# A decoder layer's attention stage: the first score tile of each batch is computed one round later, and the order of three engines changes around it

**Profile.** How to read it: one execution, slowest core, us unless ns; L and a number is a source line. 1 busy time by engine, 2 the same in 40 slices (tenths; PEclk the granted TensorE clock), 3 DMA queues, 4 the chain that set the end, 5 groups by cost and what they waited for, 6 DMA issues and landing times. The chain is left out here.

```text
span 3420.3 us, 48961 instructions
## 1 busy us (share of the span) xinstructions
PE 3139.9 (92%) x13398; PEld 1891.3 (55%) x13399; DVE 2486.1 (73%) x4326; ACT 970.8 (28%) x2134; POOL 1948.1 (57%) x1967
## 2 busy tenths in 40 slices
PE   7999969999999999999949999999959999999992
PEld 6888834444444444444426666666636666666661
DVE  5888879999999999999938999999843223223226
ACT  5888830000000000000016666565521111111111
POOL 4566678888888888888834555555532222222220
PEclk9999989999999999999969999999979999999996
DMA  4555431111111111111032333333322223223236
GB/s 120 172 175 184 166 137 59 58 49 49 49 54 71 49 49 49 51 68 49 31 114 76 107 107 95 101 104 113 98 90 43 45 45 46 45 45 46 45 46 204
DMA packets 248174, 282.59 MB, mean 83 GB/s; under 512 B 71488, under 2 KB 225600, under 8 KB 244032
## 3 DMA queue, kind: packets, MB, share of 16 engines
q1 hardware_dynamic: 200640, 222.12, 20.6%
q0 software_dynamic: 25728, 34.75, 6.0%
q10 hardware_dynamic: 21760, 25.17, 2.2%
HBM read 153.64 MB, written 128.33 MB: 82 GB/s over the span
## 5 line engine op out<-in xcount | busy, mean ns | idle before, releaser
L790 POOL TENSOR_TENSOR sc_z<-sc_ou,sc_coef 128x512 f32<-128x512 f32 x510 | 538.1, 1055 | 187.7 <-DVE sc_ou L806 187.7
L856 PE MATMUL sc_state<-sc_z,nident 128*128 128x512 f32 x1020 | 544.5, 615 | 41.1 <-POOL sc_z L790 40.5
L1785 POOL DMA_INDIRECT x_d<-e_y,e_to x136 | 212.0, 1559 | 597.2 <-ACT e_y L1766 575.4
L769 POOL TENSOR_TENSOR sc_x<-sc_coef 128x512 f32<-128x512 f32 x512 | 540.1, 1055 | 9.9 <-DMA sc_coef<-coef_d 9.9
L856 PE MATMUL sc_state<-sc_x,ident 128*128 128x512 f32 x1024 | 525.0, 595 | 18.8 <-POOL sc_x L769 18.5
L806 DVE TENSOR_REDUCE sc_ou<-sc_prod 128x64 f32<-128x1024 f32 x510 | 486.7, 954 | 17.5
L1800 DVE COPY e_h_t<-e_ht_p 128x512 f32<-128x512 f32 x136 | 94.0, 691 | 418.4 <-PE e_ht_p L1731 418.4
L856 PEld LDWEIGHTS sc_state<-sc_z,nident 128*128 128x128 f32 x1020 | 174.1, 188 | 359.4 <-POOL sc_z L790 291.0
L907 ACT COPY sc_ou<-sc_o_p 128x128 f32<-128x128 f32 x64 | 13.9, 269 | 1258.7 <-PE sc_o_p L861 1258.7
L839 DVE TENSOR_TENSOR sc_prod<-sc_state,sc_coef 128x1024 f32<-128x1024 f32 x256 | 312.7, 1221 | 48.9 <-DMA o_d<-sc_ou 16.7
L861 PEld LDWEIGHTS sc_o_p<-sc_r_prod,ident 128*128 128x128 f32 x1024 | 194.5, 190 | 212.4 <-issue 208.4
(11 more groups left out here) (246 smaller groups left out, 5479.0 us busy)
## 6 DMA issues: line engine op xcount, KB each, us to landing
coef_d<-coef SPq DMA_DIRECT2D x64, 768.0 KB, 4.4
sc_coef<-coef_d SPq DMA_DIRECT2D x32, 1536.0 KB, 6.1
e_x<-xs_d SPq DMA_DIRECT2D x136, 128.0 KB, 2.0
bg_in<-bg_d SPq DMA_DIRECT2D x32, 512.0 KB, 3.9
m_send_row<-x_d SPq DMA_DIRECT2D x64, 256.0 KB, 3.1
x_in<-in_x_dram SPq DMA_DIRECT2D x32, 256.0 KB, 5.2
bg_d<-gate SPq DMA_DIRECT2D x64, 128.0 KB, 1.7
bg_d<-bonus SPq DMA_DIRECT2D x64, 128.0 KB, 3.9
```

The costliest lines, as they stand in the source:

```text
L769: ins = pool.tensor_tensor(wide(x[:, r % 2, h]), by_i(coef[:, slot(r, V_)].rearrange("p (h f i) -> p h f i", h=HQ, f=2)[:, :, h]), by_j(co ...
L790: pool.tensor_tensor(wide(z[:, h]), by_i(ou[:, U_AT, :, h]), by_j(coef[:, slot(r, B_)]), ALU.mult).then_inc(z_ok[h], 1)
L856: return pe.matmul(state[h][:], weights[:], src, start=start, stop=True, skip_group_check=True)
L1785: pool.indirect_dma_start(x2_d, bass.IndirectOffsetOnAxis(to[:, m, 0:1], 0), y[:, s], None, compute_op=ALU.add).then_inc(added, 16)
```

**Starting point.**

- time, median of 3: 3422.42 us (3421.83 to 3427.51)
- profiled execution, its time and its span: 3421.83 us, 3420.3 us
- VectorE, TensorE, GpSimd busy, 1900 to 2100 us of the span: 181.51, 186.33, 112.56 us of 200
- rounds of `attend` in 1850 to 2250 us (70 shifts, four a round): 17.5, so 22.9 us each
- one `shift` on VectorE: its reduce and its subtract, mean: 1.15 + 1.16 us
- transpose of zz or x2 on TensorE, four of them: 0.65 us
- mu and oc on VectorE: 0.68 and 0.69 us
- the router's choice of the second expert (`choose_second`, even rounds only), from its first instruction to the next work: 2.1 us
- normalise of x1 on VectorE, two instructions: 0.73 us
- VectorE waiting for scores, 1900 to 2350 us, in total: 3.9 us, 9 times, 0.4 us at most
- TensorE waiting for zz, the same stretch, in total: 8.4 us, 10 times, 1.5 us at most
- granted TensorE clock in 1900 to 2350 us: 1.00

**Computes.**

```python
o_flat = ((o - mu) * rsqrt(var + EPS)).reshape(Bn, Tn, C) * gn_weight + gn_bias   # per head: oc, rs, zz
y1 = (o_flat + bonus) * g @ W_o                                                   # bonus and g: bg_in
x1 = layernorm(x + y1)
scores = einsum('bhqd,bhkd->bhqk', qh, kh) * scale       # qh from x1, kh and vh from ctx
attn = softmax(scores)                                   # shift = subtract the row's maximum
x2 = layernorm(x1 + (einsum(attn, vh) @ Wo + bo))
router_logits = x2 @ moe_router                          # then top 2 of 8
```

**Change tried.** On TensorE `scores(0)` of a batch moves from the end of one round to the start of the next, behind the transposes of x2 and zz; x2's transpose moves to the front of the round; `scores(1)` moves behind the output projection, and `scores(2)` behind the transpose of the context, with a wait for the router's logits of the round before. `turn_probs` of the second half is then one call. On VectorE `shift(0)` moves from the end of one round to the next one, between mu and oc, and `shift(3)` moves ahead of the multiply that makes zz. On ScalarE the second `exp` moves behind the copies of the logits.

```diff
--- before.py
+++ after.py
@@ -1193,20 +1193,22 @@
                     return pe.matmul(cols, ones[:], seen[:, 0:GT].rearrange("p n e -> p (n e)"), start=False, stop=True)
 
                 def round_(j, par, i, g, a, b, c, r, m):
+                    if r:
+                        wait(pe, "x2", j - 3)
+                        turn(c_p, x2).then_inc(S["x2t"], 1)
                     if a:
                         wait(pe, "z", j)
                         wait(pe, "q_ok", j - 1)
                         turn(a_p, zz).then_inc(S["zt"], 1)
+                    if b:
+                        scores(j - 2, par, 0)
                     if c:
                         values(j, 1 - par, 0)
-                    if r:
-                        wait(pe, "x2", j - 3)
-                        turn(c_p, x2).then_inc(S["x2t"], 1)
-                    if b:
-                        scores(j - 2, par, 1)
                     if a:
                         wait(pe, "zt_ok", j)
                         times(a_p, z_t, w_o, C).then_inc(S["y"], 1)
+                    if b:
+                        scores(j - 2, par, 1)
                     if r:
                         wait(pe, "x2t_ok", j - 3)
                         last = times(c_p, x2_t, router, NE)
@@ -1215,15 +1217,15 @@
                         last.then_inc(S["lg"], 1)
                     if c:
                         values(j, 1 - par, 1)
-                    if b:
-                        scores(j - 2, par, 2)
                     if a:
+                        wait(pe, "lg_ok", j - 4)
                         wait(pe, "ld_ctx", j * 16)
                         if r:
                             wait(pe, "lg_ok", j - 3)
                         wait(pe, "y2_ok", j - 3)
                         pe.transpose(c_p[:, 0:LKV], ctx_in[:], ident[0:LKV, 0:LKV]).then_inc(S["ctx"], 1)
                     if b:
+                        scores(j - 2, par, 2)
                         turn_probs(j - 2, 0, range(0, 2))
                     if a:
                         wait(pe, "ctx_ok", j)
@@ -1246,11 +1248,7 @@
                     if a:
                         queries(j)
                     if b:
-                        turn_probs(j - 2, 1, range(0, 2))
-                    if a:
-                        scores(j - 1, 1 - par, 0)
-                    if b:
-                        turn_probs(j - 2, 1, range(2, 4))
+                        turn_probs(j - 2, 1, range(SG))
                 pe.wait_ge(m_const, 6)
                 rounds(pe, round_)
                 wait(pe, "lg_ok", B)
@@ -1297,8 +1295,6 @@
                     if g:
                         wait(act, "oc", j + 1)
                         act.activation(flat(sq[:]), flat(oc[:]), ACT.Square).then_inc(S["sq"], 1)
-                    if b:
-                        exp(j - 2, 0, 1)
                     if r:
                         wait(act, "lg", j - 3)
                         if m and par == 0:
@@ -1308,6 +1304,8 @@
                         act.copy(logits[:, par * TT:(par + 1) * TT].rearrange("p t e -> p (t e)"), c_p[:, 0:TT * NE]).then_inc(S["lg_ok"], 1)
                         if m and par == 0:
                             weigh(i - 3)
+                    if b:
+                        exp(j - 2, 0, 1)
                     if a:
                         wait(act, "mv1", j)
                         inverse_root(norms["n1"][3][:], norms["n1"][2][:], norms["n1"][1][:, :, 1:2], "lv1", "rstd1", j, 1.0)
@@ -1457,6 +1455,9 @@
                         src = o_in[:].rearrange("p t q (h e) -> p (t q h) e", e=D)
                         wait(dve, "ld_o", (j + 1) * (16 * TT))
                         dve.tensor_reduce(mu[:], src, AX.X, ALU.add).then_inc(S["mu"], 1)
+                    if b:
+                        shift(j - 2, 0)
+                    if g:
                         wait(dve, "mu", j + 1)
                         wait(dve, "zz", j)
                         dve.scalar_tensor_tensor(heads(oc[:]), over(mu[:]), -1.0 / D, src, ALU.mult, ALU.add).then_inc(S["oc"], 1)
@@ -1501,12 +1502,12 @@
                         wait(dve, "rden", j - 2)
                         wait(dve, "y2", j - 3)
                         dve.tensor_tensor(flat(at_t[:]), num_p[:], rden_t[:], ALU.mult).then_inc(S["at"], 1)
+                    if b:
+                        shift(j - 2, 3)
                     if g:
                         wait(dve, "rs", j + 1)
                         wait(dve, "zt", j)
                         dve.tensor_tensor(heads(zz[:]), heads(oc[:]), over(rs[:]), ALU.mult).then_inc(S["zz"], 1)
-                    if b:
-                        shift(j - 2, 3)
                     if c:
                         wait(dve, "y2", j - 2)
                         wait(dve, "x1b", j - 2)
@@ -1517,8 +1518,6 @@
                         wait(dve, "x2_st", (j - 3) * 16)
                         wait(dve, "x2t", j - 3)
                         normalise("n2", x2, y2, "rstd2", "x2", j - 2)
-                    if a:
-                        shift(j - 1, 0)
                 rounds(dve, round_)
                 choose_second(NG - 1)
                 dve.tensor_tensor(seen[:, GT], seen[:, GT - 1], both[:, GT - 1], ALU.add).then_inc(ended, 1)
```

**Predicted.** VectorE was taken to set the attention stage's pace, stalled by the chain through zz: 2.6 + 1.0 - 0.2 = 3.4 us a round, times about 30, less some overlap, gives 95 us more: 3515 us, range 3450 to 3550.

**Outcome.** Change in run time: +2.5%.

The changed kernel takes 3510.02 us (3507.96 to 3516.02) beside 3424.15 us of the kernel before: the ratio is 1.0253, 95% interval 1.0235 to 1.0271. It is 86 us slower. The profiled execution took 3511.97 us with a span of 3510.4 us.

The account below looks back on a forecast made before the run.

Parts of the forecast that it names:

- one smaller step: For the whole kernel: some of the new waiting overlaps idle time already there, about 1 us a round; 95 us, not 102.
- the sum: Added VectorE waiting per attention round: 2.6 + 1.0 - 0.2 = 3.4 us, times about 30 rounds.
- First term: Attention round, zz multiply to first scores: 7.5 us, VectorE has 4.9 us of work, so stalls about 2.6 us.
- Second term: VectorE at shift(1), scores(1) behind values(0) and output projection: about 2.1 us idle in odd rounds, 1.0 us on average.
- The other side: Attention stage: zz chain hidden, normalise of x2 undisturbed by GpSimd; about 1.0 plus 0.2 us a round won, 3384 us; faster: 0.10.

**Why the prediction was right.**

The prediction was 3515 us, some 95 us more than before, as waits of VectorE for its scores; measured were 3510 us, 86 us more. The mechanism and its two terms were right; one smaller step, which took 7 us off the sum for overlap with other idle time, was only half right.

**What bounds the stage.** The prediction took VectorE to set the pace of the attention stage, busy 181.5 of 200 us before, so that new waits on it make the time. That held: its waits for scores in the stage grew from 22.4 to 121.7 us, by 99 us, and the kernel by 86 us.

**The main cause.** scores(u) is TensorE's making of a batch's score tile u, and VectorE's shift(u) reads that tile. On TensorE the first two score tiles of a batch were placed behind work that they do not need: scores(0) behind the transposes of x2 and zz, scores(1) behind the output projection. With scores(0) at the front of the round and scores(1) ahead of the projection, and all the rest of the change left in, the kernel took 3429.5 us: 80 of the 86 us were gone, and VectorE's waits for scores were down from 121.7 to 40.8 us. TensorE's matmuls run in the order of the program; the Trainium skill says so on the page "PSUM — Partial Sum Buffer", section "Engine vs sequencer instructions", and in the trace every scores(0) starts right behind the transposes.

**First term: the chain through zz.** Predicted were 7.5 us from the zz multiply to the first scores, of which VectorE can fill 4.9, so a stall of 2.6 us a round. In the changed kernel's timeline that stall is 2.37 us in odd rounds and 2.44 us in even ones, with GpSimd's last pass over zz as what TensorE waited for. (Of the 4.9 us, 4.2 were VectorE's block of work on y2, read in one round; in the next round before it took 4.9, as the two normalises of x2 took 2.37 us there and not 1.70. In the changed kernel it takes 4.3 us, from 2114.07 to 2118.35, so the reading served.) A fifth pass over zz, 1.3 us, made the rounds at full TensorE clock 1.3 us longer (25.7 to 27.0 us), so the chain is tight. (The whole kernel became 74 us longer by it, since in 13 of the last 25 rounds TensorE also lost clock.) With the multiply put back ahead of shift(3) only 22 us came back, though: the transpose of x2, which in the changed kernel ends 0.5 us before that of zz begins, then holds scores(0). The prediction did not name this second holder; it did not matter for the sum.

**Second term: scores(1) behind the output projection.** Predicted were 2.1 us in every second round, the even ones being filled by `choose_second`, the router's choice of the second expert on VectorE. The trace has 1.75 us in odd rounds and 0.12 us in even ones. With scores(1) alone put ahead of the projection 18 us came back, since 0.58 us stay: it still has to wait until shift(0) has read the shared PSUM tile.

**The sum.** 2.4 us, plus half of 1.75, less the 0.2 us of before, is 3.0 us a round, where 3.4 was predicted, and the rounds grew by 2.8 (22.9 to 25.7). The prediction took 30 rounds and 7 us off for overlap with other idle time. The windows from VectorE's first to its last instruction of the stage, before and then after, show how much of that there was:

```profile
1759.30:2537.30 778.00, 698.63 (x5282) 462.98 (x5282) 666.09 (x1379) 444.22 (x928) 395.75 (x344) 0.97 0.32 98
```

```profile
1760.40:2627.30 866.90, 717.34 (x5282) 465.15 (x5282) 659.20 (x1379) 443.95 (x928) 380.83 (x344) 0.97 0.29 88
```

The stage grew by 88.9 us (the two profiled executions differ by 90.1 us, the medians by 86). VectorE's idle time in it grew by 95.8 us and its waits for scores by 99.3, so other idle time took up 3.5 us, half of what was taken off. VectorE's own work got 6.9 us shorter, which the prediction did not have in its sum. It lies in two groups of its instructions (whole stage, before and then after; busy time, mean ns of one):

```profile
L1438 DVE TENSOR_SCALAR x<-y,n_mv,n_rstd 128x256 f32<-128x256 f32 x128 | 81.7, 680 | 22.9 <-ACT n_rstd L1285 22.9
...
L1507 DVE TENSOR_TENSOR zz<-oc,rs 128x512 f32<-128x512 f32 x32 | 26.1, 814 | 0.6 <-ACT rs L1285 0.6
```

```profile
L1436 DVE TENSOR_SCALAR x<-y,n_mv,n_rstd 128x256 f32<-128x256 f32 x128 | 78.1, 653 | 23.4 <-ACT n_rstd L1283 23.4
...
L1510 DVE TENSOR_TENSOR zz<-oc,rs 128x512 f32<-128x512 f32 x32 | 22.5, 703 | 0.7 <-ACT rs L1283 0.7
```

The normalising of x1 and x2 went from 81.7 to 78.1 us and the zz multiply from 26.1 to 22.5 us. Both meet GpSimd's work, and a later zz changes what meets what: before, the zz multiply ran beside a GpSimd instruction in 31 of 32 rounds and took 0.82 us in the mean there; in the changed kernel it did so once, and took 0.68 us in the other 31. The Trainium skill, "SBUF — State Buffer", section "SBUF: two separate sides", says that VectorE and GpSimd share one pair of ports, which a VectorE instruction takes if it is in a 2-port mode, or if it has two inputs in SBUF while a GpSimd instruction reads SBUF, and that the loser waits for the other's whole instruction. The durations agree: two normalises of x2 take 1.79 us beside GpSimd's passes and those of x1 0.73 us with GpSimd idle, a difference of 1.06 us beside a pass of 1.27 us. No run here took GpSimd away to prove it. With only zz made late, on the kernel before, the waits for scores grew by 24 us, VectorE's busy time fell by 8 and the kernel took 13 us more.

**The other side.** The case in which the zz chain stays hidden and the kernel gets faster, to 3384 us, needed scores(0) to be free of zz. Even with scores(0) ahead of it and scores(1) ahead of the projection the kernel took 3429.5 us, 6 us more than before. The part of the case that was real, shorter VectorE work, gave about 7 us; it had been put at 1.0 us a round, but the two normalises of x2 still take 1.79 us beside the later passes.

**What the work on the chip corrected.** The two positions do not add up. Alone, an early scores(0) returned 33 us and an early scores(1) 18 us, together they returned 80. I had expected 0, 27 and 59: the sign of the interaction was right, the sizes were off by up to 33 us, because I had scores(1) 1.1 to 1.3 us too late. What stays open is how the last 6 us, 18 us more waits less 8.5 us of VectorE's work and other small terms, divide among the later zz, ScalarE's later `exp` and the joined `turn_probs`; no run separated them.

**What to carry to other kernels.**

When a producer's tile moves behind other work on an in-order engine, add up the whole loop from the consumer's last input back to the tile, and compare it with the work that the consumer has in between: 7.5 us against 4.9 us gave a stall of 2.6 us a round here, and 2.4 us was measured. Fix such waits in pairs, since the next position in line takes over what the first gives back (33 + 18 us alone, 80 us together). And put ahead what the pacing engine reads next; what only has to be done within the round goes behind it.

**What the runs showed of the hardware.**

A wait on TensorE can cost more than its length. In the changed kernel TensorE waited 0.54 or 0.62 us for zz in each round, and its granted clock stayed at 1.00. With a fifth GpSimd pass over zz it waited 1.96 or 2.04 us, and in 13 of the last 25 rounds the clock fell: to 0.53 in the 2 us that followed in one of them, where scores(0) took 1.97 us in place of 1.07. 33 of the 74 us that this pass cost in the whole kernel are lost clock and not the pass.

The length of the wait alone does not decide it. The other 12 of those 25 rounds had the same waits, kept a clock of 1.00 and lasted 27.0 or 27.1 us. With scores(0) at the front of the round TensorE waited for nothing longer than 1.1 us from 2000 to 2330 us, and the clock fell there too, in two rounds of 27.3 us among rounds of 24.3 and 24.7. What else decides it no run here shows.
